# Row statistics a tile sooner, eight staging slots, b1 in row groups, and the clip of the quantised weights on Pool

### Which function is being tuned?

```python
xn = layernorm(x)                       # no gain, no bias, D = 1024
# attention branch
h = xn @ W1 + b1                        # 1024 -> 2048
a, g = split(h, 2)
y = depthwise_conv(a * sigmoid(g), softmax(w))   # 15 taps, 16 heads of 64 channels
attn = y @ W2 + b2
# FFN branch, both linear layers with quantised operands
act_quant(x): s = 127 / max(|x|) per row;   clip(round(x * s), -128, 127) / s
weight_quant(w): s = 1 / mean(|w|), whole w; clip(round(w * s), -1, 1) / s
f = act_quant(xn) @ weight_quant(w1).T  # 1024 -> 4096
f = silu(depthwise_conv3(f) + b)
f = act_quant(f) @ weight_quant(w2).T   # 4096 -> 1024
out = x + attn + f
```

### What was edited?

The rows' moments of tile p + 3 are computed, and Pool's chain on them started, at the head of step p and not at its end; x is loaded a tile further ahead. Staging has eight slots, four of them in memory that the quantised weights fill later, and the last 15 units whose magnitudes are summed (units 1 to 15) stay where they were loaded and are not loaded again. Quantising is spread over tiles 15 to 32 in steps of four and three units. Pool clips. The four rows of b1 lie in four groups of 32 partitions, and one matmul over 32 rows adds each, all four behind the first set of W1; before, two matmuls over 128 rows ended each set. The Toeplitz matmuls alternate between the two heads of a bank. VectorE's order in a step differs for even and odd tiles. The preparation of b1's rows has fewer operations (not shown).

```diff
-SLOTS = 4
+RING = 8
+KEPT = 16
 MU_STEP = 5
-QU_STEP = 4
 QU_FROM = 15
...
+MU_ORDER = list(range(KEPT, NU)) + [0] + list(range(1, KEPT))
+QU_LOADS = [0] + list(range(KEPT, NU))
+N_LOADS = NU + len(QU_LOADS)
...
+def load_slot(n):
+    if n < NU:
+        u = MU_ORDER[n]
+        if 1 <= u < KEPT:
+            return u - 8 if u >= 12 else 8 + u
+        return n % RING
+    r = n - NU
+    return r % 4 if r >= 33 else r % RING
...
-        i = (p - QU_FROM) * QU_STEP
-        return [("qu", u) for u in range(i, min(NU, i + QU_STEP))]
+    if p >= QU_FROM:
+        i = sum(qu_step(t) for t in range(QU_FROM, p))
+        return [("qu", u) for u in range(i, min(NU, i + qu_step(p)))]
...
+def qu_step(p):
+    return 4 if p % 2 or p == 32 else 3
...
+    def slot_buf(i):
+        if i < 4:
+            return stg[:, i * D:(i + 1) * D]
+        return land[i + 8] if i < 8 else land[i - 8]
...
-            if p + 4 < NT:
-                sp_x(e, p + 4)
+            if p + 5 < NT:
+                sp_x(e, p + 5)
...
+    def pool_clip(e, kind, u):
+        if kind == "mu":
+            return
+        buf = slot_buf(load_slot(qu_load(u)))
+        e.wait_ge(a_t, u + 1)
+        e.tensor_scalar(buf, buf, MAGIC + 1.0, MAGIC - 1.0, Alu.min, Alu.max).then_inc(p_cl, 1)
...
-        for p in range(2, NT):
-            pool_rstd(e, p)
+        pool_rstd(e, 2)
+        for p in range(0, NT + 1):
+            if p + 3 < NT:
+                pool_rstd(e, p + 3)
+            for kind, u in bg_units(p):
+                pool_clip(e, kind, u)
...
-        if ks[-1] == KC - 1:
-            if p == 0 and s == 0:
-                e.wait_ge(v_br, 1)
-            e.matmul(g[:, 0:512], bsel[:, (2 + s) * 128:(3 + s) * 128], brow[:], start=False, stop=True)
-            e.matmul(a[:, 0:512], bsel[:, s * 128:(s + 1) * 128], brow[:], start=False, stop=True).then_inc(t_w[s], 1)
+            end = s == 1 and kc == KC - 1
+            e.matmul(g[:, 0:512], lhs, w[:, D + 512 * s:D + 512 * s + 512], start=(s == 0 and kc == 0), stop=end,
+                     skip_group_check=True)
+            i = e.matmul(a[:, 0:512], lhs, w[:, 512 * s:512 * s + 512], start=(s == 0 and kc == 0), stop=end,
+                         skip_group_check=True)
+        if s == 1 and ks[-1] == KC - 1:
+            i.then_inc(t_w[1], 1)
+    def pe_bias(e, p):
+        if p == 0:
+            e.wait_ge(v_br, 1)
+            e.wait_ge(p_set, 1)
+        else:
+            e.wait_ge(v_gl[1], p)
+        for b, q in ((0, 2), (1, 0), (2, 3), (3, 1)):
+            i = e.matmul(bk[b][:, 0:512], onesb[32 * q:32 * q + 32, :], brow[32 * q:32 * q + 32, :],
+                         start=(b >= 2), stop=(b < 2), skip_group_check=True)
+        i.then_inc(t_w[0], 1)
...
-            for hp in range(2):
-                h = 4 * u + 2 * cc + hp
-                for j, (tau, lo, hi, o) in enumerate(((2 * G, 7, 142, 0), (2 * G + 1, 0, 135, 121),
-                                                      (2 * G + 2, 0, 7, 249), (2 * G - 1, 135, 142, 0))):
-                    if tau < 0:
-                        continue
+            for j, (tau, lo, hi, o) in enumerate(((2 * G, 7, 142, 0), (2 * G + 1, 0, 135, 121),
+                                                  (2 * G + 2, 0, 7, 249), (2 * G - 1, 135, 142, 0))):
+                if tau < 0:
+                    continue
+                for hp in range(2):
+                    h = 4 * u + 2 * cc + hp
...
             pe_w1(e, p, 0, range(0, KC))
+            pe_bias(e, p)
...
+    def act_mu(e, n):
+        buf = slot_buf(load_slot(n))
+        e.wait_ge(d_bg[load_slot(n)], 16 * load_count(n))
+        u = load_unit(n)
+        out = buf
+        if 1 <= u < KEPT:
+            out = land[0]
+            e.wait_ge(a_abs, n)
+        e.activation(out, buf, Act.Abs, accum_out=qsum[:, u:u + 1]).then_inc(a_abs, 1)
+        m = n + RING - 1
+        if n == 0:
+            e.wait_ge(v_w1, KC)
+            e.wait_ge(a_w1, KC)
+            for m in range(4, RING):
+                bg_load(e, m)
+        else:
+            e.wait_ge(a_abs, n)
+            if m == NU - KEPT + 1:
+                e.wait_ge(a_w2, KC)
+            if m < NU + 4:
+                bg_load(e, m)
...
-        e.wait_ge(v_cl, u + 1)
+        buf = slot_buf(load_slot(qu_load(u)))
+        e.wait_ge(p_cl, u + 1)
...
-                for kind, u in units[0:2]:
+            elif p < NT:
+                for kind, u in units[0:1]:
+                    act_bg(e, kind, u)
+                act_sig(e, p, 0)
+                for kind, u in units[1:2]:
                     act_bg(e, kind, u)
...
-    def dve_clip(e, kind, u):
-        if kind == "mu":
-            return
-        n = NU + u
-        buf = stg[:, (n % SLOTS) * D:(n % SLOTS + 1) * D]
-        e.wait_ge(a_t, u + 1)
-        e.tensor_scalar(buf, buf, MAGIC + 1.0, MAGIC - 1.0, Alu.min, Alu.max).then_inc(v_cl, 1)
...
-            units = bg_units(p)
             if p >= 1:
                 dve_glu(e, p - 1, 1)
+            if p + 3 < NT:
+                ln_a(e, p + 3)
             if p == 13:
                 dve_scales_split(e)
             if p == 14:
                 dve_scales(e)
-            if is_w2(p - 1):
-                dve_r(e, p - 4)
-            for kind, u in units[0:1]:
-                dve_clip(e, kind, u)
-            if p + 2 < NT:
-                ln_b(e, p + 2)
-            for kind, u in units[1:2]:
-                dve_clip(e, kind, u)
-            if p < NT:
-                dve_glu(e, p, 0)
-            if p + 1 < NT:
-                dve_nT(e, p + 1)
-            for kind, u in units[2:3]:
-                dve_clip(e, kind, u)
-            if is_w2(p):
-                dve_r(e, p - 4)
+            if p % 2 == 0:
+                if p < NT:
+                    dve_glu(e, p, 0)
+                if p + 1 < NT:
+                    dve_nT(e, p + 1)
+                if p + 2 < NT:
+                    ln_b(e, p + 2)
+                if is_w2(p):
+                    dve_r(e, p - 4)
+            else:
+                if p + 2 < NT:
+                    ln_b(e, p + 2)
+                if p < NT:
+                    dve_glu(e, p, 0)
+                if p + 1 < NT:
+                    dve_nT(e, p + 1)
+                if is_w2(p - 1):
+                    dve_r(e, p - 4)
             if p + 2 < NT:
                 ln_c(e, p + 2)
-            for kind, u in units[3:]:
-                dve_clip(e, kind, u)
-            if p + 3 < NT:
-                ln_a(e, p + 3)
```

More of the change, by code:

```diff
@@ L44, with load_unit, load_count, qu_load @@
 NU = 64
-SLOTS = 4
+RING = 8
+KEPT = 16
 MU_STEP = 5
-QU_STEP = 4
 QU_FROM = 15
+MU_ORDER = list(range(KEPT, NU)) + [0] + list(range(1, KEPT))
+QU_LOADS = [0] + list(range(KEPT, NU))
+N_LOADS = NU + len(QU_LOADS)
+def load_unit(n):
+    return MU_ORDER[n] if n < NU else QU_LOADS[n - NU]
+def load_slot(n):
[6 more added lines that the diff above has]
+    return r % 4 if r >= 33 else r % RING
+def load_count(n):
+    return sum(load_slot(m) == load_slot(n) for m in range(n + 1))
+def qu_load(u):
+    return MU_ORDER.index(u) if 1 <= u < KEPT else NU + QU_LOADS.index(u)
+def loads_after(u):
+    n0 = qu_load(u)
+    later = [n for n in range(n0 + 1, N_LOADS) if load_slot(n) == load_slot(n0)]
+    return later[:1]
 def bg_units(p):
@@ L54, in bg_units @@
         return [("mu", u) for u in range(p * MU_STEP, min(NU, (p + 1) * MU_STEP))]
-    if p >= QU_FROM and (p - QU_FROM) * QU_STEP < NU:
-        i = (p - QU_FROM) * QU_STEP
-        return [("qu", u) for u in range(i, min(NU, i + QU_STEP))]
+    if p >= QU_FROM:
+        i = sum(qu_step(t) for t in range(QU_FROM, p))
+        return [("qu", u) for u in range(i, min(NU, i + qu_step(p)))]
     return []
+def qu_step(p):
+    return 4 if p % 2 or p == 32 else 3
 def build_nc():
@@ L109, in build_nc @@
     sg = sa("sg", [128, 2 * 512])
-    stg = sa("stg", [128, SLOTS * D])
+    stg = sa("stg", [128, 4 * D])
     W2s = sa("W2s", [128, KC * D], BF16)
@@ L118, in build_nc @@
     brow = sa("brow", [128, 512], BF16)
-    bsel = sa("bsel", [128, 4 * 128], BF16)
     lnc = sa("lnc", [128, 2 * 24])
@@ L155, in build_nc @@
     b1m = rt[:, D + 512:2 * D]
+    b2m = rt[:, 512:D]
     zero = convT[:, 0:1144]
@@ L170, in build_nc @@
     d_n = [sem("d_n0"), sem("d_n1")]
-    d_bg = [sem(f"d_stage{i}") for i in range(SLOTS)]
+    d_bg = [sem(f"d_stage{i}") for i in range(8 + 12)]
     d_nw = [sem("d_win0"), sem("d_win1")]
@@ L180, in build_nc @@
     p_q = sem("p_h_scaled")
+    p_cl = sem("p_w_clipped")
     a_exp = sem("a_exp")
@@ L207, in build_nc @@
     v_r = sem("v_attn")
-    v_cl = sem("v_w_clipped")
     v_sp = sem("v_scale_split")
@@ L306, in sp @@
         sp_n(e, 0)
+        sp_x(e, 4)
         for p in range(0, 33):
@@ L432, in pe_w1 @@
             w = W1s[:, kc * E2:(kc + 1) * E2]
-            e.matmul(g[:, 0:512], lhs, w[:, D + 512 * s:D + 512 * s + 512], start=(kc == 0), stop=False)
```

(69 more changed lines are left out.)

### What does the profiler show before the change?

One profiled execution on the slowest core, in us unless ns is written; L12 is line 12 of the kernel. 1 busy time (PEld: TensorE's weight loads), 2 busy tenths in 40 slices (PEclk: granted clock), 3 DMA queues, 4 the chain that ended last, 5 costly groups with the idle time before them and its releaser, 6 DMA issues.

```text
span 1525.6 us, 29748 instructions; the slowest of 8 cores (1511.2 to 1525.6 us)
## 1 busy us (share of the span) xinstructions
PE 1376.4 (90%) x9385; PEld 828.2 (54%) x9447; DVE 1130.2 (74%) x2038; ACT 873.0 (57%) x1256; POOL 420.3 (28%) x502
## 2 busy tenths in 40 slices
PE   0559999999989986799999999999999999999998
PEld 0234444444444444566666666666666666666653
DVE  5445656777677537888888888888888888888883
ACT  1576664678777536655555555555555555555540
POOL 2111111121212000333334324324323333333335
PEclk9889999999999999999999999999999999999999
DMA  9999885577667231113322222232232232232132
GB/s 287 275 253 279 283 268 180 188 230 230 210 219 229 105 72 56 15 43 61 83 54 57 72 69 57 70 71 57 70 71 57 61 81 57 50 91 57 44 82 83
DMA packets 123513, 186.08 MB, mean 122 GB/s; under 512 B 76368, under 2 KB 76384, under 8 KB 123360
## 3 DMA queue, kind: packets, MB, share of 16 engines
q1 hardware_dynamic: 97776, 95.09, 20.2%
q10 hardware_dynamic: 20608, 71.31, 15.8%
q0 software_dynamic: 4976, 17.79, 6.8%
HBM read 141.05 MB, written 43.11 MB: 121 GB/s over the span
## 4 chain that ended last, share of the span: by engine, by line
PE 50%; DVE 23%; issue 10%; DMA 8%; ACT 5%; POOL 2%; DVEq 1%; ACTq 1%; SPq 0%; POOLq 0%
PE bk L490 19%; PE bk L507 9%; PE bk L509 6%; DMA stg<-fw1t 5%; DVE tapA L928 5%; DVE mx L947 4%; PE bT L509 3%; PE bk L433 3%; PE bk L434 3%; PE bk L474 2%; DVE ro L995 2%; PE bk L473 2%; ACT tapA L651 2%; DVE y L932 2%; DMA xr<-xin 1%
## 5 line engine op out<-in xcount | busy, mean ns | idle before, releaser
L490 PE MATMUL bk<-nTw,q 128*128 128x258 bf16 x4096 | 510.0, 274 | 27.6 <-DVE y L932 24.4
L490 PEld LDWEIGHTS bk<-nTw,q 128*128 128x128 fp8e4 x4096 | 394.6, 98 | 146.1 <-issue 42.0
L651 ACT ACTIVATE tapA<-bk,cb_c,cw_c 128x256 f32<-128x256 f32 x512 | 282.6, 559 | 319.5 <-PE bk L490 298.2
L507 PE MATMUL bk<-q,n2T 128*128 128x512 fp8e4 x1024 | 387.4, 378 | 2.7 <-DVE n2T L981 2.6
L928 DVE SCALAR_TENSOR_TENSOR tapA<-bk,cw_c,tapA 128x256 f32<-128x256 f32 x512 | 245.5, 479 | 81.5 <-ACT tapA L651 77.9
L932 DVE SCALAR_TENSOR_TENSOR y<-bk,cw_c,tapA 128x256 f32<-128x256 f32 x512 | 247.7, 484 | 63.9 <-DVE tapA L928 24.0
L390 POOL TENSOR_TENSOR qt<-h2a,s2b 128x1024 f32<-128x1024 f32 x64 | 151.0, 2364 | 403.8 <-DVE n2T L981 217.3
L390 POOL TENSOR_TENSOR qt<-h2b,s2b 128x1024 f32<-128x1024 f32 x64 | 152.4, 2392 | 271.2 <-DVE n2T L981 184.4
L434 PE MATMUL bk<-W1s,xnT 128*128 128x512 bf16 x526 | 202.9, 386 | 2.6 <-issue 2.4
L433 PE MATMUL bk<-W1s,xnT 128*128 128x512 bf16 x508 | 196.9, 388 | 0.1
L509 PE MATMUL bT<-q,n2T 128*128 128x512 fp8e4 x512 | 193.9, 379 | 0.0
(11 more groups left out here) (109 smaller groups left out, 1482.2 us busy)
## 6 DMA issues: line engine op xcount, KB each, us to landing
stg<-fw1t ACTq DMA_DIRECT2D x64, 512.0 KB, 6.9
stg<-fw2t ACTq DMA_DIRECT2D x64, 512.0 KB, 5.5
xr<-xin SPq DMA_DIRECT2D x33, 512.0 KB, 7.8
scr_r<-rt SPq DMA_DIRECT2D x32, 512.0 KB, 6.0
ro<-scr_r SPq DMA_DIRECT2D x32, 512.0 KB, 3.4
ro<-xin POOLq DMA_DIRECT2D x32, 512.0 KB, 5.7
out<-ro SPq DMA_DIRECT2D x32, 512.0 KB, 3.3
scr_n<-nT SPq DMA_DIRECT2D x33, 256.0 KB, 5.1
```

The source lines that it names most:

```text
L490: i = e.matmul(bank[:, 0:258], q1[:, kc * HID + hc * 128:kc * HID + (hc + 1) * 128], nTw[:, o:o + 258], start=(kc == 0), stop=(kc == KC - 1))
L507: e.matmul(b0[:, 0:512], lhs, q2[:, hc * D:hc * D + 512], start=(hc == 0), stop=(hc == HC - 1))
L651: e.activation(tapA[:, (k % 3) * WIN:(k % 3 + 1) * WIN], bank[:, 1:1 + WIN], Act.Identity, bias=cbc[:, hc:hc + 1], scale=cwc[:, hc * 3 + 1 ...
```

### How fast was the old version?

| | |
|---|---|
| time, median of 3 executions | 1520.98 us |
| lowest, highest | 1519.6, 1584.16 us |
| the profiled execution: its time, its span (slowest core) | 1527.42, 1525.6 us |
| spans of the 8 cores | 1511.2 to 1525.6 us |
| busy: TensorE, VectorE, ScalarE, Pool | 1376.4, 1130.2, 873.0, 420.3 us |
| first matmuls of the FFN on the chain that ended last | 549.24 us |
| W2 matmuls (L473): idle before them, almost all for VectorE's add of b2 (L881) | 32.1 us |
| the clip of one unit on VectorE (L889) | 0.69 us |
| Pool's product of two 128x1024 f32 operands (L390), one | 2.36 us |
| VectorE's wait for Pool before `ln_b` (L836), 60 to 300 us | 29.7 us, 16 tiles |
| 8 transposes; 16 Toeplitz matmuls of one group of heads | 0.61; 0.56 us |

### What did the forecast say?

Transfers were taken to bound the start, VectorE the next twenty tiles (ScalarE becoming the next limit), and TensorE the unchanged FFN. The sum 5 + 40 - 8 = 37 us gave 1484 us, range 1464 to 1511.

### What happened to the run time?

The kernel now needs 0.7% less time.

The changed kernel takes 1511.01 us (median; 1510.38 and more) beside 1522.26 us for the kernel before in the same runs: ratio 0.993, 95% interval 0.9908 to 0.9953. So it is about 11 us faster, where 37 us were forecast. (In a few executions of either kernel the cores of a die run slower, up to 1595.94 us; the ratios are of the others.)

What follows compares the result with a forecast made beforehand.

Steps and rivals of the forecast that it cites:

- Quantising: the step that failed: 18 tiles while units are quantised: 13.4 us a tile instead of 15.3, 1.9 us less each.
- The forecast's counter-case: Quantising tiles: ScalarE, held up by Pool's clips, runs in step at 14.5 us a tile; 1506 us; within 2% 0.37.
- A second term: The two tiles before quantising: 12.5 us a tile instead of 15.3, 2.8 us less each; twenty tiles give 40 us.
- The two-operand price: Pool's clip, for which ScalarE now waits, priced by the two-operand 2.36 us as under 2.4 us.
- What set the old pace: Twenty tiles after about 235 us: VectorE sets 15.3 us a tile, by four clips of 0.69 us and waiting for rstd.
- The first 235 us: Start to about 235 us: transfers set the pace; eight slots keep more outstanding, at most 287 GB/s seen; 5 us gained.
- TensorE's own need: TensorE's work a tile: 13.2 us, near 12.3 us if row-group biases and interleaved column halves overlap.
- The switch to the FFN: Change from quantising to FFN: quantising to tile 32, not 30, gives some 8 us back.
- the tiles from 13 on: Twenty tiles after about 235 us: 1.9 times 18 plus 2.8 times 2 is 40 us gained.

### Why was the prediction wrong?

The forecast was 1484 us, 37 us less than before, with a range to 1511; the kernel took 1511.01 us beside 1522.26.

**The main cause of the measured outcome.** The change gains where the weights are quantised, but only 13 us over tiles 17 to 32, since it puts Pool's clip behind Pool's chain of ten tiny operations, which itself waits for VectorE's moments. ScalarE works in order and needs the clipped unit before it goes on; it waited 56.0 us for clips that take 1.04 us each, and TensorE stood 17.8 us for ScalarE's copies. With the first clip of a step put ahead of the chain, and nothing else changed, the kernel took 1491.24 us (0.9777 of the kernel before; the change is 0.993) and that wait was 8.9 us. With the clip back on VectorE it took 1497.59 us. The second cause is the start: tile 3 came 13.3 us later. With only the moments of tile 4 back at their old place the kernel took 1506.87 us (ratio 0.9881, so 0.5% less).

**Quantising: the step that failed.** The forecast gave 1.9 us a tile for this stretch, from 15.3 to 13.4. It said of ScalarE that it "now waits for Pool's clip, which by the two-operand 2.36 us is under 2.4 us", and made its 13.4 us from what TensorE and ScalarE have to do. It priced the duration of the clip and left out its place in Pool's order: up to 4.1 us of waiting for 1.04 us of work. With the clip in time, a tile took 13.5 us, so 13.4 was right for that kernel, in part by luck: TensorE's share in it was put at 12.3 us and is 12.8 (below). As written it took 14.9. The forecast's counter-case, ScalarE held up by Pool's clips at 14.5 us a tile and 1506 us in all, is what happened.

A second term was too large: the pace of 15.3 us before was read from 330 us on and given to all of tiles 13 to 33. Up to tile 17 the kernel before took only 13.5 us a tile, so these four tiles gained 1.3 us and not the forecast's 9.4 (5.6 for the two ahead of quantising, 3.8 for the next two).

The two-operand price was also too high for the clip, which has one operand. The Trainium skill ("GPSIMD Engine Reference", section 4.1, Engine selection) calls one-input work on that engine roughly line-rate, and two-input work about twice as slow as VectorE's. The trace agrees in the main: the clip of 128x1024 f32 took 1.04 us on Pool and 0.69 on VectorE; the product of two operands took 2.36 us on Pool, where VectorE's maximum of two operands of that size took 1.37 (L947 on the page before).

**What set the old pace.** The forecast laid it on VectorE's clips and its wait for rstd together. It read the wait as all of 411.1 to 416.3 us; VectorE's timeline there (core 4) has a product and a clip first, and 2.7 us of waiting. With the clips back on VectorE and the rest of the change kept, tiles 17 to 32 took 209.3 us, against 236.4 before and 223.2 with the change. The clips alone were the small part (7 us: with Pool's first clip in time the same tiles took 202.1). The large part is the earlier moments, VectorE's new order, the biases and the thinner quantising (3.5 units a tile, not four) together; these runs don't part them.

**The first 235 us.** A gain of 5 us was forecast from more transfers in flight, since transfers set the pace, with 287 GB/s as the ceiling. Both were read from the slowest core, whose 278 GB/s were the least of all eight. On core 2 the kernel before already moved 301 GB/s from 120 to 200 us, with TensorE busy for 79.0 of 80; after, it was 302. Tiles 3 to 13 took 10.8 us less. Of this, 4.6 fell to the two tiles right behind the late start, with no cause measured. Tiles 5 to 13 took 106.4 to 117.0 us by core before (108.8 at the median) and 102.6 on every core after; on core 2, already at the low end, the 3.8 us are TensorE's shorter need (below), and more transfers can have given only what the other cores gained beyond that. But the start, of which the forecast said nothing, gave 13.3 us back. VectorE asked for x of tile 4 at the head of step 1 and stood 22.9 us. With that put late it stood 26.1 us for the store of tile 0's transposed rows, and tile 3 came at 101.7 us, 8.9 us behind the kernel before. Eight slots share in it: with four loads in flight at first, on top of the late moments and the early clip, tile 3 came 3.9 us sooner. Some 5 us stay open.

**TensorE's own need.** Forecast from 13.2 to 12.3 us a tile, if row-group biases and interleaved column halves both overlap. The biases do: four matmuls of 32 rows pass in 0.33 us, from 401.00 to the next group at 401.33, where four of 128 rows took 0.22 each. The first starts 0.31 us behind the last W1 matmul, 0.1 more than their pace. (Records of a timeline, core 2: start us, us.)

```profile
400.69 0.38 PE L497 MATMUL bk<-W1s,xnT 128*128 128x512 bf16 x1
401.00 0.40 PE L510 MATMUL bk<-brow,onesb 32*128 32x512 bf16 x4
401.33 0.62 PE L470 MATMUL bT<-idb,nbf 128*128 128x128 bf16 x8
...
412.69 0.53 PE L530 MATMUL bC<-Tz,xglu 128*64 128x135 bf16 x16
413.15 0.39 PE L495 MATMUL bk<-W1s,xnT 128*128 128x512 bf16 x1
```

A pair of undisturbed tiles fell from 26.60 to 25.64 us (core 2, tiles 5 to 13): 0.48 a tile, about what the biases save, so 12.8 us and not 12.3. The Toeplitz matmuls don't overlap: sixteen take 0.46 us, from 412.69 to 413.15, and took 0.49 before. The Trainium skill ("TensorEngine Tiling (Array Packing)", section Key Properties) says that different tiles can work in parallel. The trace agrees for the four row groups and doesn't show it for the two column halves.

**The switch to the FFN.** 8 us were forecast as given back because units are quantised to tile 32. Nothing was: 23.5 us from tile 32 to the first FFN matmul, before and after. The last transposed rows' way through memory ends the wait before that matmul on all eight cores (3.2 us on the slowest core before, 3.0 after), and not the last units: these are written 2.5 to 4.7 us ahead of it.

Sum, forecast and measured: transfers and start -5 and +2.5; the tiles from 13 on -40 and -14.5; the switch +8 and 0. With the moments of tile 4 late and Pool's first clip ahead of the chain, the kernel took 1485.37 us, beside a forecast of 1484; that is in part luck. Its start and first tiles gave 2.4 us where 5 were forecast, its tiles from 13 on 36.1 where 40 were, and the 8 us of the switch were never lost.

### What carries over to other kernels?

When work moves to an idle engine, price its place in that engine's program: what stands ahead of it, and what that waits for. An engine that was busy for 28% of the time before and 33% after made ScalarE wait 56 us. Where engines run in order, an early request is only harmless when its data is there: moments taken sooner held VectorE 23 us at the start for x, and removing that wait bared another (26 us), for a store issued behind the same W2 loads.

### What did the runs show of the hardware?

Issuing a transfer isn't always short. On the sync engine the issue of one store of 256 KB took 27 to 31 us from 47 us on (core 2), in every version; it ended about when the last of the eight W2 loads of 512 KB, issued there before it, had landed (77.2 and 77.3 us before, 76.2 and 76.5 after). The issue of the load behind it took 1.7 us before, and 14.7 us with the store of tile 1 ahead of the second load of x. So a wait for a transfer can in part be one for its issue: in the changed kernel VectorE waited for x of tile 4 from 67.4 us, its issue began at 76.3 and it landed at 90.2. It need not be for the most part: in the version with the 14.7 us, VectorE waited for tile 0's store from 70.3 us, whose issue had ended at 77.3 and which landed at 96.7.

Four matmuls over 32 rows each, in four row groups and four PSUM banks, passed in 0.33 us. Sixteen matmuls of 64 columns of weights, alternating between the two column halves, took 0.46 us, hardly less than without (0.49). Pool's single-operand clip took 1.04 us, less than half of its product of two operands (2.36 us).
